# A graph network on one core: attention over windows with segmented maxima and one-hots broadcast from memory

## Chip, core and metric

The kernel runs on one core of a Trainium2 chip. The metric is the device time of one execution in microseconds (us). TensorE (PE in the rows) multiplies matrices, VectorE (DVE), ScalarE (ACT) and GpSimd (POOL) work on tensors, and SyncE (SP) mostly issues DMAs. PEclk in the rows is the clock granted to TensorE as a share of 2.4 GHz.

## What is computed

There are 6250 nodes with 128 features and 106250 directed edges: 100000 drawn ones and one from each node to itself, sorted by their target dst. The first layer smooths the features in ten steps (the last over a ReLU, a residual and a layer norm); the second is an attention in which every edge takes part twice, once at its src and once at its dst:

```python
def _appnp(x, src, dst, norm, n_nodes):
    h = x
    def step(xk, _):
        msg = norm[:, None] * xk[src]
        agg = jax.ops.segment_sum(msg, dst, num_segments=n_nodes)
        return ((1.0 - ALPHA) * agg + ALPHA * h, None)
    xK, _ = jax.lax.scan(step, x, None, length=K)
    return xK
...
seg = jnp.concatenate([edge_list[:, 0], edge_list[:, 1]])
s_node = node_emb @ w_n
s_edge = edge_emb @ w_e
raw = s_node[seg] + jnp.concatenate([s_edge, s_edge]) + b
score = jax.nn.leaky_relu(raw, negative_slope=0.2)
m = jax.ops.segment_max(score, seg, num_segments=n_nodes)
...
ex = jnp.exp(score - m[seg])
denom = jax.ops.segment_sum(ex, seg, num_segments=n_nodes)
...
agg = jax.ops.segment_sum(att[:, None] * ee2, seg, num_segments=n_nodes)
out = jax.nn.gelu(agg, approximate=False)
```

## The kernel before

The nodes are cut into 49 windows of 128. The phases follow each other: slots (a place for every edge in a list sorted by src), keys and the adjacency matrix (built as dense blocks by one-hots), the smoothing, the nodes' own scores and layer norm, the windows of the attention, and the output. Other branches exist for graphs that are too unevenly spread for this form; with these inputs they are not taken.

**Smoothing** (`steps`). A step has 49 visits, one for each window of outputs; a visit is 49 matmuls of 256 columns (L1023) into one of seven PSUM accumulators. Nine steps run here. SyncE loads the 49 blocks of the matrix for each visit, ScalarE scales half of the finished accumulator (L1044), VectorE combines the halves into the next step's features, and only then is the accumulator free. Beside it the edges' own rows (128 attributes and some numbers such as the score) are written into two lists in memory, sorted by dst and by src: in the first LIST_STEPS = 8 steps, seven chunks each. For a chunk SyncE fetches columns of 125 edges, VectorE fills in the numbers (`fill`: L921 sums products to the score), ScalarE stores the rows in order of dst (`keep_rows`), and GpSimd scatters them in order of src, one indirect DMA for each column (`scatter`, L945), then waits for all of the chunk before it frees the buffer. Chunks have 15 or 16 columns; 4 columns are left for the step after. Each engine has one queue in program order, so an engine's work for the list stands between its work for the smoothing. After the last step GpSimd drains and forms the largest score over all partitions (L1006).

**Windows** (`windows_phase`). For its 128 nodes a window holds 19 tiles of 128 edges sorted by dst (n = 0) and 19 sorted by src (n = 1). Its steps are:

- VectorE (`one_hot`): each edge's place within the window, L1558; its score lifted above zero, L1561; and two one-hots of 19 x 128 columns, L1565.
- ScalarE (`score_tiles`, L1629, for n = 0) and GpSimd (`spread`, L1686, for n = 1) multiply the one-hots with the lifted scores.
- TensorE (`turn`) transposes all 38 one-hots, which ScalarE copies back from PSUM, and all 38 score tiles, of which VectorE takes the maxima for each node (`maxima`, ten reductions, L1573).
- VectorE makes from these the table of each node's maximum and own score in three bf16 pieces (L1576 to L1585); TensorE looks it up for every edge by the turned one-hots (`look_up`, L1742).
- VectorE makes each edge's score minus its maximum (`weigh`, L1590 to L1598), ScalarE takes the exponent (L1651), and the one-hots are multiplied with the weights (`weighted_rows`, L1525): tiles of n = 0 on VectorE, of n = 1 on GpSimd.
- TensorE sums the rows of the edges by these weights (`sum_up`, L1751).

The helper `by_three` writes the loop over windows with three windows in its body, since most buffers exist three times. Window w + 1 is turned while w is weighed.

## Time and profile before

| | |
|---|---|
| time, median of 3 runs | 4380.15 us (4378.1 to 4385.61) |
| profiled execution: time, span | 4382.27 us, 4379.9 us |
| mean granted clock of TensorE | 0.946 |
| TensorE busy | 3722.5 us, 85% of the span |
| VectorE busy | 2672.2 us, 61% |
| GpSimd busy | 1598.6 us, 36% |
| ScalarE busy | 1200.6 us, 27% |
| adjacency, about | 195 to 623 us |
| smoothing, about | 651 to 3082 us |
| windows, about | 3184 to 4306 us |

The span is the time from the first to the last instruction that the profile shows; the execution's own time is 2.4 us longer. The busy shares are means over stages of very different make, so they don't tell by themselves which engine sets the time: that has to be read in each stage. Stages here are places on the span's axis, which begins at 0 with the first instruction.

### The profile page before, as it was taken

What the parts mean: (1) busy time and instruction counts of PE and PEld (TensorE: products, weight loads), DVE (VectorE), ACT (ScalarE), POOL (GpSimd) and SP (SyncE); (2) the same over time, 40 slices, a digit from 0 to 9 for tenths busy, and PEclk for the clock granted to TensorE, in tenths of its full rate; (3) what the DMA queues carried; (4) which work ended last, traced back from release to release, by engine and by line L of the source; (5) the groups of instructions that cost most, each with busy time, mean ns of one, the idle gap of its engine ahead of it and who ended that gap; (6) DMA issues with size and microseconds to landing.
All of it is one profiled execution on the core that took longest, in us unless ns stands there. A gap on an engine that the chain in (4) does not pass through costs nothing. (4 is left out here: it accounts for less than half of the span.)

```text
span 4379.9 us, 95462 instructions
## 1 busy us (share of the span) xinstructions
PE 3722.5 (85%) x35780; PEld 3359.7 (77%) x35780; DVE 2672.2 (61%) x4526; ACT 1200.6 (27%) x3009; POOL 1598.6 (36%) x989
## 2 busy tenths in 40 slices
PE   3199979969999999999999999999158888888882
PEld 3188868858888888888888888888147777777772
DVE  9588858983333333333333333333669999999996
ACT  8388850000000000000000000000044555555551
POOL 0300000005444445454444454544134444444441
PEclk9999989989999999999999999999578999999996
DMA  3066664447777777787777777876133222223330
GB/s 101 27 250 249 249 275 167 149 128 236 231 224 230 215 231 230 226 232 226 230 228 222 231 218 230 232 229 203 38 120 118 114 110 115 111 117 118 118 118 29
DMA packets 290431, 780.15 MB, mean 178 GB/s; under 512 B 65243, under 2 KB 182700, under 8 KB 269700
## 3 DMA queue, kind: packets, MB, share of 16 engines
q1 hardware_dynamic: 213082, 663.23, 47.1%
q0 software_dynamic: 68416, 58.37, 4.9%
q10 hardware_dynamic: 8786, 56.53, 3.4%
q8 instruction: 99, 1.62, 0.2%
q14 instruction: 48, 0.39, 0.0%
HBM read 543.47 MB, written 233.62 MB: 177 GB/s over the span
## 5 line engine op out<-in xcount | busy, mean ns | idle before, releaser
L1023 PE MATMUL z_ps<-v_pieces,space 128*128 128x256 f16 x21609 | 2375.2, 274 | 83.2 <-DVE v_pieces L1073 44.0
L1023 PEld LDWEIGHTS z_ps<-v_pieces,space 128*128 128x128 fp8e4 x21609 | 2120.3, 98 | 338.1 <-issue 86.2
L945 POOL DMA_INDIRECT edge_list_src<-stage,place x850 | 1014.6, 1194 | 1419.7 <-issue 829.9
L1066 DVE SCALAR_TENSOR_TENSOR v_z<-z_ps,k_keep,z_part 128x128 f32 (+1 forms) x441 | 154.4, 350 | 1178.5 <-ACT z_part L1044 1173.8
L1044 ACT ACTIVATE z_part<-z_ps,k_keep 128x128 f32<-128x128 f32 x441 | 161.8, 367 | 2302.6 <-PE z_ps L1023 1802.9
L1751 PE MATMUL w_ps_sum<-w_rows,w_weights 128*128 128x129 f32 x3724 | 440.5, 277 | 22.3 <-ACT v_total L1658 22.3
L1751 PEld LDWEIGHTS w_ps_sum<-w_rows,w_weights 128*128 128x128 f32 x3724 | 423.1, 191 | 33.8 <-ACT v_total L1658 33.8
L1686 POOL TENSOR_TENSOR w_scores<-w_hot,w_lifted 128x2432 f32<-128x2432 bf16 x49 | 208.4, 4254 | 522.1 <-DVE w_hot L1565 494.1
L1722 PE MATMUL w_ps_hot<-w_ident,w_hot 128*128 128x128 bf16 x1862 | 215.5, 245 | 204.5 <-ACT w_hot_turned L1644 177.9
L1629 ACT ACTIVATE w_scores<-w_hot,w_lifted 128x128 f32<-128x128 bf16 x931 | 288.1, 390 | 294.2 <-DVE w_hot L1565 294.2
L1731 PE MATMUL w_ps_max<-c_ident,w_scores 128*128 128x128 f32 x1862 | 343.8, 313 | 9.7 <-POOL w_scores L1686 8.4
L1722 PEld LDWEIGHTS w_ps_hot<-w_ident,w_hot 128*128 128x128 bf16 x1862 | 152.6, 109 | 255.6 <-ACT w_hot_turned L1644 222.0
L1525 POOL TENSOR_TENSOR w_weights<-w_hot,w_weight 128x2432 f32<-128x2432 bf16 x49 | 325.1, 6634 | 62.7 <-ACT w_weight L1651 51.6
L716 ACT ACTIVATE a_matrix<-a_ps 128x784 fp8e4<-128x784 f32 x392 | 322.5, 824 | 65.8 <-PE a_ps L676 39.8
L687 PE MATMUL a_psz<-v_pieces,a_matrix 128*128 128x256 f16 x2401 | 324.1, 272 | 9.1 <-issue 7.5
L1573 DVE TENSOR_REDUCE w_cand<-w_ps_max 128x1 f32<-128x512 f32 (+1 forms) x490 | 292.9, 659 | 23.1 <-PE w_ps_max L1731 21.9
L1644 ACT CAST w_hot_turned<-w_ps_hot 128x512 bf16<-128x512 f32 (+1 forms) x490 | 268.4, 558 | 59.8 <-PE w_ps_hot L1722 41.9
L1565 DVE TENSOR_TENSOR w_hot<-w_row,w_place 128x2432 bf16<-128x2432 bf16 x98 | 259.0, 2685 | 0.0
L687 PEld LDWEIGHTS a_psz<-v_pieces,a_matrix 128*128 128x128 fp8e4 x2401 | 226.2, 97 | 38.8 <-issue 19.3
L1731 PEld LDWEIGHTS w_ps_max<-c_ident,w_scores 128*128 128x128 f32 x1862 | 238.4, 165 | 10.5 <-POOL w_scores L1686 8.5
L676 PE MATMUL a_ps<-a_hot_col,a_hot_low 128*128 128x196 f16 x1568 | 201.9, 250 | 11.0 <-DVE a_hot_col L616 9.9
L1595 DVE TENSOR_TENSOR w_score<-w_edge_pair,w_rows 128x38 f32<-128x38 f32 x49 | 204.7, 4178 | 1.7
(262 smaller groups left out, 2482.2 us busy)
## 6 DMA issues: line engine op xcount, KB each, us to landing
space<-adjacency SPq DMA_DIRECT2D x441, 784.0 KB, 4.8
edge_list_src<-zeros SPq DMA_DIRECT2D x49, 1263.5 KB, 6.0
w_rows<-edge_list_dst SPq DMA_DIRECT2D x49, 1263.5 KB, 5.5
w_rows<-edge_list_src SPq DMA_DIRECT2D x49, 1263.5 KB, 8.0
edge_list_dst<-stage ACTq DMA_DIRECT2D x48, 872.8 KB
stage<-in_edge_attr_dram SPq DMA_DIRECT2D x48, 840.0 KB
adjacency<-a_matrix SPq DMA_DIRECT2D x49, 784.0 KB
edge_list_src<-stage,place POOLq DMA_INDIRECT x850
```

The lines of the kernel that those rows point to most:

```text
L687: m = eng.matmul(ps_step[r % 2], matrix[r % 3][:, w, :], pieces[0][:, w, :], start=w == 0, stop=w == W - 1)
L716: eng.activation(matrix[b][:, :, 4 * FINE * u:4 * FINE * (u + 1)] .rearrange("p w (k f) -> p k w f", f=2 * FINE), psum[(r * UNITS + u) % R ...
L945: eng.indirect_dma_start(k["list"][1], bass.IndirectOffsetOnAxis(ap=place[b][:, e:e + 1], axis=0), stage[b][:, e, :], None).then_inc(scatt ...
L1023: m = eng.matmul(out, matrix[b][:, w, :], pieces[par][:, w, :], start=w == 0, stop=w == W - 1)
L1525: eng.tensor_tensor(weights[:, first:end, :], hot[b][:, :, :, :].rearrange("p n t m -> p (n t) m")[:, first:end, :], weight[b][:, first:en ...
L1565: eng.tensor_tensor(hot[b][:, n, :, :], rowb[:, :].unsqueeze(1).broadcast_to([P, CAP, P]), place[:, n, :].unsqueeze(2).broadcast_to([P, CA ...
L1573: eng.tensor_reduce(cand[:, g:g + 1], ps_max[g % RING][:, 0:(end - t) * P], X, ALU.max).then_inc(max_read, 1)
L1629: m = eng.activation(scores[:, n, i, :], hot[b][:, n, i, :], ACT.Copy, scale=lifted[b][:, n, i:i + 1])
L1644: eng.copy(hot_turned[:, n, t:end, :].rearrange("p t n -> p (t n)"), ps_hot[g % 2][:, 0:(end - t) * P]).then_inc(hot_copied, 1)
L1722: m = eng.matmul(ps_hot[g % 2][:, (i - t) * P:(i - t + 1) * P], hot[b][:, n, i, :], identb[:, :], start=True, stop=True)
L1731: m = eng.transpose(ps_max[g % RING][:, (i - t) * P:(i - t + 1) * P], scores[:, n, i, :], c["ident"][:, :])
L1751: m = eng.matmul(ps_sum[:, 0:P + 1], weights[:, i, :], rows[b][:, i // CAP, i % CAP, 0:P + 1], start=i == 0, stop=i == 2 * CAP - 1)
```

## The change

**Maxima of dst.** The edge list sorted by dst holds a node's edges next to each other. The list is now built in six steps instead of eight (chunks of 20 and 21 columns, four left). Behind the last of these steps ScalarE writes the scores and the dst numbers of all edges to memory (`store_scores`), waits until both lists are complete, cuts from them in a loop one row of 2432 for each window, and loads the 49 rows into 49 partitions. In the next step VectorE forms a running maximum which starts anew wherever dst changes (`segment_maxima`), ScalarE stores it (`save_maxima`), and GpSimd gathers for each node the value at its last edge, 49 indirect DMAs (the positions `node_end` come from four operations of VectorE and one matmul in the slots phase).

**Maxima of src.** VectorE takes the maximum over the 19 score tiles elementwise, w_highest; one transpose on TensorE and one reduction give the maxima of the nodes.

**Turned one-hots.** The places are written to memory in bf16, read back broadcast to all partitions (two DMAs of 128 x 2560 for a window, on SyncE's queue), and compared with the partition's number on VectorE (`turn`). The transposes and ScalarE's copies of them are gone.

**Rows and weights.** Each kind of rows has its own buffers (four for src) and is loaded one or two windows ahead. Only src has a full one-hot, of 20 x 128 and laid out in pairs. Weighted tiles are no longer products of a one-hot: each is one compare and multiply with two scalars, w_place and w_weight, 15 of them on ScalarE by the src one-hot and 23 on VectorE (`weigh`, from BY_ACT = 15). GpSimd has no work in the windows. TensorE's sums are split in four parts between the transpose and the look-ups (EARLY = 6, MIDDLE_TILES = 14). The loop now has twelve windows in its body.

**Around it.** ones_e is a broadcast constant. The semaphores of the first two phases are cleared, with a barrier of all engines. Buffers of the smoothing are shared with the new maxima.

```diff
-        LIST_STEPS = STEPS - 2
+        LIST_STEPS = STEPS - 4
...
+            for par in range(2):
+                if between[par]:
+                    between[par](eng)
+                one_step(LIST_STEPS + 1 + par, par, lambda half, u, size: None)
+
+        def store_scores(eng):
+
+            eng.wait_ge(edge_scored, 1)
+            for n, tile in enumerate((count, k["end1"][0])):
+                flat = k["scores"][n:n + 1, :].squeeze(0)
+                for lo, hi in s.PARTS:
+                    eng.dma_start(flat[lo * s.ET:hi * s.ET].rearrange("(p t) -> p t", t=s.ET),
+                                  tile[lo:hi, :]).then_inc(seg_stored, 16)
+                eng.dma_start(flat[s.edges:s.edges + s.TAIL * s.ET].rearrange("(p t) -> p t", t=s.ET),
+                              k["end1"][0][0:s.TAIL, :]).then_inc(seg_stored, 16)
+            all_rowed(eng)
+            eng.wait_ge(freed, 2 + ALL_CHUNKS)
+            eng.wait_ge(seg_stored, 16 * 2 * (len(s.PARTS) + 1))
+            with eng.Fori(0, W) as w:
+                begin = eng.value_load(k["begin"][0:1, bass.ds(w, 1)], min_val=0, max_val=s.edges)
+                eng.dma_start(k["window_scores"][bass.ds(w, 1), :, :].squeeze(0),
+                              k["scores"][:, bass.ds(begin, s.WS)]).then_inc(seg_cut, 16)
+            eng.wait_ge(seg_cut, 16 * W)
+            eng.dma_start(staged[0:W, :, 0:s.WS], k["window_scores"]).then_inc(seg_loaded, 16)
+
+        def segment_maxima(eng):
+
+            ch = Chain(eng, seg_dve)
+            value, owner = staged[0:W, 0, 0:s.WS], staged[0:W, 1, 0:s.WS]
+            other = products[0:W, 0:s.WS]
+            eng.wait_ge(seg_loaded, 16)
+            ch.add(eng.memset(other[:, 0:1], 0.0))
+            ch.link(eng.tensor_tensor(other[:, 1:s.WS], owner[:, 1:s.WS], owner[:, 0:s.WS - 1], ALU.not_equal))
+            ch.link(eng.tensor_scalar(other, other, -BIG, None, ALU.mult))
+            eng.tensor_tensor_scan(owner, other, value, -BIG, ALU.add, ALU.max).then_inc(seg_ready, 1)
+
+        def save_maxima(eng):
+
+            eng.wait_ge(seg_ready, 1)
+            eng.dma_start(k["window_maxima"].rearrange("(w e) a -> w (e a)", w=W),
+                          staged[0:W, 1, 0:s.WS]).then_inc(seg_saved, 16)
...
-            eng.tensor_reduce(now[:, :, SCORE], product[:, 0:size, :], X, ALU.add).then_inc(filled, 1)
-            eng.wait_ge(filled, n + 1)
-            ch.link(eng.tensor_reduce(chunk_most[:, :], now[:, :, SCORE], X, ALU.max, apply_absolute_value=True))
+            ch.link(eng.tensor_reduce(count[cols], product[:, 0:size, :], X, ALU.add))
+            eng.tensor_scalar(now[:, :, SCORE], count[cols], 0.0, None, ALU.add).then_inc(filled, 1)
+            ch.link(eng.tensor_reduce(chunk_most[:, :], count[cols], X, ALU.max, apply_absolute_value=True))
...
+            eng.wait_ge(seg_saved, 16)
+            for w in range(W):
+                eng.indirect_dma_start(v["best_dst"][:, w:w + 1], None, k["window_maxima"],
+                                       bass.IndirectOffsetOnAxis(ap=k["node_end"][:, w:w + 1], axis=0))\
+                   .then_inc(best_in, 16)
+            eng.wait_ge(best_in, 16 * W)
...
-                steps(eng, body, lambda *chunk: keep_rows(eng, *chunk))
+                steps(eng, body, lambda *chunk: keep_rows(eng, *chunk), between=(store_scores, save_maxima))
...
-                steps(eng, body, lambda *chunk: fill(eng, *chunk), lambda: finish_slots(eng))
+                steps(eng, body, lambda *chunk: fill(eng, *chunk), lambda: finish_slots(eng),
+                      (lambda eng: eng.drain().then_inc(edge_scored, 1), segment_maxima))
...
+            ch.link(eng.tensor_scalar(mean[:, :], k["deg0"][:, :], 0.0, -BIG, ALU.is_equal, ALU.mult))
+            ch.add(eng.tensor_tensor(v["best_dst"][:, :], v["best_dst"][:, :], mean[:, :], ALU.add))
...
+                def load_src(a):
+                    eng.wait_ge(multiplied, a.j + 1)
+                    eng.dma_start(rows[SRC_][a.ring(4)][:, :, :].rearrange("p q f -> p (q f)"),
+                                  listed[bass.ds(a.j, 1), :, :].squeeze(0)).then_inc(loaded[SRC_][a.ring(4)], 16)
+
...
+                def store_places(n, a):
+                    eng.wait_ge(placed[n], a.j + 1)
+                    eng.dma_start(bounce[n][bass.ds(a.j, 1), :, :].squeeze(0),
+                                  place16[n][a.ring(len(place16[n]))][:, :]).then_inc(bounced[n], 16)
+
+                def spread_places(n, a):
+                    eng.wait_ge(bounced[n], 16 * (a.j + 1))
+                    eng.wait_ge(looked[n], a.j + 1)
+                    row = bounce[n][bass.ds(a.j, 1), :, :].rearrange("w p t -> w (p t)").broadcast_to([P, P * CP])
+                    eng.dma_start(turned[n][:, :, :].rearrange("p e t -> p (e t)"), row).then_inc(spread[n], 16)
...
+                def body(a, two=True, one=True):
+                    if two:
+                        load_src(a.plus(2))
+                    if one:
+                        load_dst(a.plus(1))
+                        spread_places(SRC_, a.plus(1))
+                    if two:
+                        store_places(SRC_, a.plus(2))
+                    if one:
+                        store_places(DST, a.plus(1))
+                        spread_places(DST, a.plus(1))
...
+                def one_hot(a):
+
+                    r = rows[SRC_][a.ring(4)]
+                    eng.tensor_scalar(lifted[a.ring(2)][:, :], r[:, :, SCORE], k["lift"][:, 0:1], None, ALU.add)
+                    eng.wait_ge(placed[SRC_], a.j + 1)
+                    eng.wait_ge(by_act, BY_ACT * (a.j + 1))
+                    eng.tensor_tensor(hot[a.ring(3)][:, :, :, :],
+                                      rows2[:, :, :].unsqueeze(1).broadcast_to([P, CP // 2, P, 2]),
+                                      place16[SRC_][a.ring(2)][:, :].rearrange("p (t i) -> p t i", i=2).unsqueeze(2)
+                                      .broadcast_to([P, CP // 2, P, 2]), ALU.is_equal).then_inc(hots, 1)
...
+                def highest_of(a):
+
+                    eng.wait_ge(scored, a.j + 1)
+                    eng.tensor_reduce(highest[:, :], scores[:, :, :].rearrange("p t n -> p n t"), X,
+                                      ALU.max).then_inc(reduced, 1)
+
+                def turn(n, a):
+
+                    eng.wait_ge(spread[n], 16 * (a.j + 1))
+                    t = turned[n][:, :, :]
+                    eng.tensor_scalar(t, t, c["col"][:, 0:1], None, ALU.is_equal).then_inc(turns[n], 1)
...
+                def weigh(a):
+
+                    eng.wait_ge(weighed, a.j + 1)
+                    eng.wait_ge(multiplied, 4 + a.j)
+                    for t in range(BY_ACT, 2 * CAP):
+                        n, q = (SRC_, t) if t < CAP else (DST, t - CAP)
+                        eng.tensor_scalar(weights[:, t, :], rowb[:, :],
+                                          place[n][a.ring(len(place[n]))][:, q:q + 1],
+                                          weight[a.ring(2)][:, t:t + 1], ALU.is_equal, ALU.mult).then_inc(by_dve, 1)
...
+                def body(a, before=True, now=True, one=True, two=True):
+                    if now:
+                        highest_of(a)
+                        turn(SRC_, a)
+                        table(a)
+                    if before:
+                        weigh(a.plus(-1))
+                    if now:
+                        turn(DST, a)
+                    if two:
+                        name_places(SRC_, a.plus(2))
+                        one_hot(a.plus(2))
+                    if one:
+                        name_places(DST, a.plus(1))
+                    if now:
+                        score_edges(a)
...
+                def body(a, before=True, two_before=True, now=True, one=True):
+                    if before:
+                        weigh(a.plus(-1))
+                    if two_before:
+                        take_sums(a.plus(-2))
+                    if one:
+                        score_tiles(a.plus(1))
+                    if now:
+                        exponent(a)
...
+                def body(a, before=True, now=True):
+                    if before:
+                        sum_up(a.plus(-1), 0, EARLY)
+                    if now:
+                        eng.wait_ge(reduced, a.j + 2)
+                        eng.transpose(ps_max[:, 0:P], highest[:, :], c["ident"][:, :]).then_inc(flat, 1)
+                    if before:
+                        sum_up(a.plus(-1), EARLY, BY_ACT)
+                    if now:
+                        look_up(SRC_, a)
+                    if before:
+                        sum_up(a.plus(-1), BY_ACT, BY_ACT + MIDDLE_TILES)
+                    if now:
+                        look_up(DST, a)
+                    if before:
+                        sum_up(a.plus(-1), BY_ACT + MIDDLE_TILES, 2 * CAP)
...
+                nc.clear_and_free_semaphores(spent)
+                nc.all_engine_barrier()
```

How the instructions move is shown at three places. The first is ScalarE's queue where the list is complete. Before, its last chunk is stored behind the scaling of the eighth step, and the phase goes on:

```order
L1043 REGISTER_ALU
L1044 ACTIVATE z_part<-z_ps,k_keep 128x128 x7
L853 REGISTER_ALU
L853 COMPARE_AND_BRANCH
L931 DMA edge_list_dst<-stage 112x266
L931 DMA edge_list_dst<-stage 13x266
L1040 UNCONDITIONAL_BRANCH
```

And the same queue now; L899 to L904 are the loop over windows and the load of what it cut, and L1113 behind it is the scaling of the next step:

```order
L894 DMA edge_scores<-k_dst 3x850
L899 UNCONDITIONAL_BRANCH
L899 ISA
L900 TENSOR_LOAD k_begin
L900 ISA x2
L901 ISA
L901 DMA window_scores<-edge_scores 2x2432
L899 REGISTER_ALU
L899 COMPARE_AND_BRANCH
L904 DMA stage<-window_scores 49x2x2432
L862 UNCONDITIONAL_BRANCH
L862 ISA
```

A loop of 49 windows stands on ScalarE ahead of the scaling of the step after the list. The second place is VectorE in one window of the attention. Before:

```order
L1558 TENSOR_SCALAR w_place<-w_rows,k_first_node 128x19 x2
L1561 TENSOR_SCALAR w_lifted<-w_rows,k_lift 128x19 x2
L92 REGISTER_ALU
L1565 TENSOR_TENSOR w_hot<-w_row,w_place 128x2432 x2
L1590 TENSOR_REDUCE w_edge_pair<-w_ps_pair 128x76
L1593 REGISTER_ALU
L1595 TENSOR_TENSOR w_score<-w_edge_pair,w_rows 128x38
L92 REGISTER_ALU
L1596 SCALAR_TENSOR_TENSOR w_score<-w_score 128x38
L92 REGISTER_ALU
L1598 TENSOR_TENSOR w_score<-w_score,w_edge_pair 128x38
L1601 ISA
```

Now VectorE's queue goes, from the last piece of the table on, through the turned one-hot of dst, the one-hot and places of coming windows, and the scores (w_turned is what the broadcast filled, _s and _d are src and dst):

```order
L1728 TENSOR_TENSOR w_pieces<-w_best,w_pieces 128x1
L1710 TENSOR_SCALAR w_turned_d<-w_turned_d,c_col 128x2560
L1685 TENSOR_SCALAR w_place_s<-w_rows_s,k_first_node 128x19
L1687 CAST w_place_s<-w_place_s 128x19
L1692 TENSOR_SCALAR w_lifted<-w_rows_s,k_lift 128x19
L1695 TENSOR_TENSOR w_hot<-w_row,w_place_s 128x2560
L1685 TENSOR_SCALAR w_place_d<-w_rows_d,k_first_node 128x19
L1687 CAST w_place_d<-w_place_d 128x19
L1747 TENSOR_REDUCE w_edge_pair<-w_ps_pair 128x76
L1751 TENSOR_TENSOR w_score<-w_edge_pair,w_rows_s 128x19
```

One one-hot is left of two, and a compare of the turned places has come in ahead of it; this piece is of the first window, and in the loop the weightings of the window before stand between L1728 and L1710, as in this piece:

```order
L1728 TENSOR_TENSOR w_pieces<-w_best,w_pieces 128x1
L1737 TENSOR_SCALAR w_weights<-w_row,w_place_s,w_weight 128x128 x4
L1737 TENSOR_SCALAR w_weights<-w_row,w_place_d,w_weight 128x128 x19
L1710 TENSOR_SCALAR w_turned_d<-w_turned_d,c_col 128x2560
L1681 ISA
```

The 23 weightings are single instructions there. The third place is TensorE in the windows. Before, ahead of the sums stand the last of the transposes of one-hots (L1722) and scores (L1731):

```order
L1722 MATMUL w_ps_hot<-w_ident,w_hot 128x128 x3
L1731 MATMUL w_ps_max<-c_ident,w_scores 128x128 x3
L1751 MATMUL w_ps_sum<-w_rows,w_weights 128x129 x19
L1737 ISA
L1742 MATMUL w_ps_pair<-w_pieces,w_hot_turned 128x6 x38
L1751 MATMUL w_ps_sum<-w_rows,w_weights 128x129 x19
```

And now, at the first look-ups (L1854), in the midst of the sums:

```order
L1867 MATMUL w_ps_sum<-w_rows_s,w_weights 128x129
L1854 MATMUL w_ps_pair<-w_pieces,w_turned_s 128x6 x19
L1865 ISA
L1867 MATMUL w_ps_sum<-w_rows_s,w_weights 128x129
L1865 REGISTER_ALU
```

The look-ups stand in two halves among the sums, and the transposes are gone but for one of 128 x 128.

## Rows read from the trace of the kernel before

**Rows 1.** Busy time by stage: us, then PE, PEld, DVE, ACT, POOL, PEclk, DMA, GB/s.

```profile
953.00:3082.00 2129.00, 2109.80 (x19208) 1884.25 (x19208) 767.28 (x2020) 143.54 (x392) 1012.20 (x848) 0.99 0.77 224
...
3184.00:4306.00 1122.00, 892.05 (x9310) 828.04 (x9310) 1021.35 (x1473) 556.79 (x1570) 533.53 (x98) 0.90 0.29 113
```

**Rows 2.** Timeline of VectorE in one window: start, duration, engine, line, operation.

```profile
3801.10 5.28 DVE L1565 TENSOR_TENSOR w_hot<-w_row,w_place 128x2432 bf16<-128x2432 bf16 x2
...
3806.73 4.26 DVE L1595 TENSOR_TENSOR w_score<-w_edge_pair,w_rows 128x38 f32<-128x38 f32 x1
...
3821.23 0.15 DVE L1577 TENSOR_REDUCE w_best<-w_cand 128x1 f32<-128x10 f32 x1
3821.42 0.27 DVE L1578 TENSOR_SCALAR w_best<-w_best,k_lift,w_pair 128x1 f32<-128x1 f32 x1
3821.73 0.16 DVE L1580 SCALAR_TENSOR_TENSOR w_pair<-w_best 128x1 f32<-128x1 f32 x1
```

**Rows 3.** Costliest groups of the page, those of the windows.

```profile
L1751 PE MATMUL w_ps_sum<-w_rows,w_weights 128*128 128x129 f32 x3724 | 440.5, 277 | 22.3 <-ACT v_total L1658 22.3
...
L1686 POOL TENSOR_TENSOR w_scores<-w_hot,w_lifted 128x2432 f32<-128x2432 bf16 x49 | 208.4, 4254 | 522.1 <-DVE w_hot L1565 494.1
...
L1629 ACT ACTIVATE w_scores<-w_hot,w_lifted 128x128 f32<-128x128 bf16 x931 | 288.1, 390 | 294.2 <-DVE w_hot L1565 294.2
...
L1573 DVE TENSOR_REDUCE w_cand<-w_ps_max 128x1 f32<-128x512 f32 (+1 forms) x490 | 292.9, 659 | 23.1 <-PE w_ps_max L1731 21.9
```

**Rows 4.** Groups of VectorE by line and shape: busy us, mean ns, idle before.

```profile
L616 DVE TENSOR_TENSOR a_hot_col<-a_cols,k_code_t 128x3136 f16<-128x3136 f16 x98 | 174.9, 1785 | 0.0
...
L880 DVE TENSOR_TENSOR_SCAN count<-ones_e,k_first_s,same 125x850 f32<-125x850 bf16 x49 | 97.5, 1989 | 5.4
...
L876 DVE TENSOR_SCALAR same<-k_win_src,k_wcol 125x850 bf16<-125x850 f16 x49 | 21.6, 441 | 0.0
...
L1561 DVE TENSOR_SCALAR w_lifted<-w_rows,k_lift 128x19 f32<-128x19 f32 x98 | 18.3, 229 | 0.0
...
L921 DVE TENSOR_REDUCE stage<-product 125x16 f32<-125x2048 f32 x8 | 18.3, 2288 | 0.3
```

**Rows 5.** Timeline of VectorE at the start of the kernel.

```profile
5.36 0.28 DVE L262 TENSOR_SCALAR c_ident<-c_row,c_col 128x128 f16<-128x128 f32 x1
5.56 0.28 DVE L263 TENSOR_SCALAR c_before<-c_row,c_col 128x128 f32<-128x128 f32 x1
```

**Rows 6.** Timeline of TensorE, the look-ups of one window.

```profile
3846.92 1.09 PE L1742 MATMUL w_ps_pair<-w_pieces,w_hot_turned 128*128 128x6 bf16 x38
```

**Rows 7.** Busy time in stretches of 2 us of one window.

```profile
3856.00:3858.00 2.00, 0.84 (x8) 0.60 (x8) 1.60 (x2) 1.93 (x7) 1.44 (x1) 1.00 1.00 425
...
3860.00:3862.00 2.00, 2.00 (x14) 1.93 (x13) 1.99 (x4) 1.30 (x3) 2.00 (x1) 0.50 0.15 61
3862.00:3864.00 2.00, 2.00 (x25) 1.93 (x23) 1.66 (x3) 1.27 (x4) 1.24 (x1) 0.93 0.00 0
```

**Rows 8.** Timeline of GpSimd, scatters of two chunks.

```profile
1001.21 1.19 POOL L945 DMA_INDIRECT edge_list_src<-stage,place  x1 [5.99 <-DVE stage L921]
...
1549.33 1.19 POOL L945 DMA_INDIRECT edge_list_src<-stage,place  x1 [5.04 <-issue]
1550.83 1.19 POOL L945 DMA_INDIRECT edge_list_src<-stage,place  x1 [0.30 <-issue]
```

**Rows 9.** Timeline of SyncE's queue (SPq), loads of two windows.

```profile
3187.74 0.34 SPq L1537 DMA_DIRECT2D w_rows<-edge_list_dst  x1
3188.26 0.33 SPq L1538 DMA_DIRECT2D w_rows<-edge_list_src  x1
3189.51 0.33 SPq L1537 DMA_DIRECT2D w_rows<-edge_list_dst  x1
```

**Rows 10.** Timelines of TensorE and GpSimd at the end of the smoothing.

```profile
3028.77 53.11 PE L1023 MATMUL z_ps<-v_pieces,space 128*128 128x256 f16 x485
...
3100.69 0.38 POOL L1006 PARTITION_ALL_REDUCE all_most_score<-most_score  x1 [12.24 <-issue]
```

## Prediction: the time after the change

> **What bounds the kernel now.** I read the busy time by stage first [rows 1]. The stretch 953 to 3082 us is the smoothing: TensorE is busy 2109.8 of 2129 us at a clock of 0.99, and nothing that this change does makes its matmuls fewer. The attention over windows takes 3184 to 4306 us, 1122 us for 49 windows or 22.9 us each, and there VectorE is the busiest engine: 1021.35 us, 91%, with TensorE at 892 us. The reader is to see in [rows 2] what a window of VectorE holds: two one-hots of 2432 elements in 5.28 us, and an addition of 38 numbers that lasts 4.26 us, which is long only because GpSimd holds a multiplication of the same length, 4254 ns, beside it [rows 3]. The sums of all maxima there are 490 reductions of 659 ns on the mean [rows 3]. So VectorE bounds this stage, partly by GpSimd, and TensorE the stage before.
>
> **The change in the attention.** Removed from VectorE per window: 10 reductions, one of the two one-hots, the weighting of the dst half by itself, the 4.26 us wait. Removed from TensorE: 38 transposes of one-hots and 38 of scores. What VectorE gets, by its order now:
> - the running maximum over 19 tiles, 2432 elements, at the 2288 ns for 2048 of L921 [rows 4]: 2.7 us.
> - two compares of 2560 16-bit elements against the partition's number. L876 needs 441 ns for 850 and L1561 229 ns for 19 [rows 4], so about 0.22 us and 0.26 ns an element: 0.9 us each, 1.8 us.
> - one one-hot of 2560, laid out in pairs as L616 is (3136 in 1785 ns [rows 4]): 1.5 us. At the rate of L1565, 2.64 us for 2432, it would be 2.8 us; I take L616, whose layout it has.
> - 23 weightings of 128 elements with two scalars from memory. Compares of that size with one such scalar start 0.20 us apart [rows 5]; with two scalars a single element takes 0.27 us [rows 2] against 0.23 us with one [rows 4]. I take 0.25 us, 5.8 us in all. Bounds: 0.20 us (4.6 us), and 0.40 us, if each runs at one element a cycle and hides nothing (9.3 us).
> - nine small chained operations for the node's table at 0.19 to 0.31 us from start to start [rows 2]: 2.0 us; names and lifts, five: 1.0 us; the scores of the edges, six with a first of 0.39 us: 1.4 us, now without GpSimd beside them.
> The sum is 16.2 us. Register work and short waits come on top; I put 0.6 us: 16.8 us a window. With the bounds it is 15.2 to 21 us.
>
> The Trainium skill ("VectorE: DVE Perf Modes", the perf-mode tier table) says that a scalar operation with source and result in SBUF runs at two elements a cycle in fp32 and that only 16-bit on both sides doubles it again. No row here has a bf16 source and an fp32 result; by that rule a weighting would be near the middle value, and by one element a cycle it would be 0.07 us more, 75 us for all 1127.
>
> The others must fit in 16.8 us. ScalarE: 19 score tiles and 15 weightings at 0.31 us (288.1 us for 931 [rows 3]), 10.5 us, with the copies and the exponent some 11.2 us, after which it waits. TensorE: 76 passes at 0.118 us (440.5 for 3724 [rows 3]), 9.0 us, look-ups 1.1 us [rows 6], one transpose: 10.4 us. DMA: a window now moves 2.6 MB of rows and twice 0.66 MB of broadcast places, 3.9 MB at the 425 GB/s of [rows 7]: 9.2 us. The rows of the next dst window are issued about 1 us into a window and needed 14 us into it; they land after some 11. The broadcast of src places is issued at 6.5 us and needed at 19.5. All that is hidden, with 3 us of cover for the rows; were it gone, every microsecond late costs 48. The start takes about 25 us (two transfers before the first compare) and the last weights and sums 9: 25 + 48 x 16.8 + 9 = 840 us, 282 less than 1122.
>
> **The change in the smoothing.** The edge list is now built in six steps instead of eight, in chunks of 20 and 21 columns instead of 15 and 16. GpSimd issues a column each 1.49 us (1.19 and 0.30), now and then with a pause of 5.04 us, and once it went on 5.99 us after its last issue, so landing takes less than that [rows 8]. A chunk of 20 is 29.9 + 5 + about 2, 37 us, and one comes each 7 windows of 5.38 us (2109.8 us for 19208 matmuls, 49 each [rows 1]), 37.7 us. It fits, barely, and two chunks of slack stand behind it: nothing.
>
> Between the list's last step and the next, ScalarE has to store the scores, wait for GpSimd's last columns, and cut 49 windows, and its scaling, for which VectorE and in the end TensorE's seven accumulators wait, is queued behind that. Let E be the end of the list's last step on TensorE. The last large chunk is filled 29 us before E and its 21 columns take 31 us and up to 7 us more, then 4 columns take 8: the loop begins at about E + 15 (12 to 22). An iteration is a load of a register, address arithmetic, one DMA and a branch. On SP the pair of a load and two DMAs repeats each 1.77 us, a second DMA being 0.52 us of it [rows 9]: 1.25 us, with a branch and a new loop turn about 1.7 us. So 49 take 83 us; with the landing of the last and one issue, ScalarE is back at E + 101. TensorE starts the next step at E + 2 and has seven accumulators, 37.7 us: it stands from E + 40 to E + 102, 62 us, and restarts at half clock, 2 us more. +64 us. Bounds of an iteration: 1.2 us (+39) and 2.6 us (+108), if the issue itself takes a microsecond more.
>
> In the step after, VectorE makes the running maximum: two passes of 2432 (2.7 and 1.5 us) and a scan, 1989 ns for 850 [rows 4], 5.7 us: 10 us, covered by the seven accumulators (without them +10). Then GpSimd gathers 49 columns at 1.49 us, 73 us within a step of 264. Nothing on the path.
>
> **At its end** the smoothing gets shorter: TensorE was done at 3081.9, but the reduction over partitions came at 3100.69, after GpSimd had waited 12.24 us for nothing shown [rows 10]; the last columns, their landing and its drains stood ahead. Now its list is long done and VectorE's last update ends 2 us behind TensorE: -17 us (bounds: 0 and -17). Four small operations, a matmul, and clearing of semaphores with a barrier: +4 us (1 to 8).
>
> **Sum**, against the profiled execution's 4382.3 us (span 4379.9, and 2.4 around it), which is 2 us above the median of 4380.15: 4382 - 282 + 64 - 17 + 4 = 4151, less those 2: about **4150 us**.
>
> **Rivals.**
> 1. *Another wait takes VectorE's place in the attention, 19.5 us a window.* For it: TensorE now idles twice a window, about 3.1 us before the second look-ups and 2 us at the turn, and [rows 7] shows such a place: busy 0.84 of 2 us at 3856 to 3858, at 1.00 of 2.4 GHz, then 0.50 at 3860 to 3862. At 1.2 GHz the first six sums and the transpose come 1 us late, and each late broadcast adds. Against: a slow TensorE is a fully busy one and the clock is back at 3862. 4150 + 48 x 2.7 = 4280 us.
> 2. *TensorE stays at 1.2 GHz*: 10.4 us become 20.8, and with its waits 21.8 us a window; 4390 us, no change. The Trainium skill ("TensorE: Matmul & The Clock Gate", HAM oscillation) warns of idle gaps inside a loop that bring this about every round; in these rows the slow part is about 4 us of 22.9.
> 3. *Slower: GpSimd does not keep up with the larger chunks.* If landing or pauses grow so that a chunk takes 45 us instead of 37, all 42 chunks wait 7.5 us: +315, 4465 us. It decides from 5.5 us a chunk (230 / 42). For it: the 98% use; against: the pauses come once in some 35 columns, not per chunk.
> 4. *The cut costs little or the weightings do*: 4150 - 75 = 4075 us, or below.
> 5. *The change does not relieve VectorE* because the parts it gained cost as much: needs 22.9 us a window, beyond my upper bound.
>
> **Numbers.** Chances: my forecast with its bounds, 4075 to 4230, 0.66; below it 0.08; rival 1, 0.14; a longer cut, up to 4300, 0.04; rival 2, 0.03; rival 3 or another slower one, 0.05. The range 4070 to 4275 leaves out no more than 2 in 10. A measurement of this kernel tells 0.2%, 9 us, from no change: faster 0.92, same 0.02, slower 0.06.
>
> **What would show it.** VectorE above 95% busy in the attention with a period near 16.8 us, the weighting's starts 0.25 us apart; no idle time there ended by a DMA. One gap of some 60 us in TensorE's row near 2600 us, where the list's last step is over, ended by ScalarE and VectorE; scatter chunks that start right behind VectorE's fills; the partition reduction 2 us behind the last update. Wrong if rows or places end VectorE's waits, if TensorE's clock is under 0.8 in the attention, or if the steps of the list exceed 267 us.

## Result and the profile after

The changed kernel takes 4275.56 us (median of 4 runs, 4269.24 to 4276.77) against 4382.88 us: a ratio of 0.975, with a 95% interval of 0.974 to 0.977. It is faster, as forecast, but by 107 us and not by the 230 of the forecast 4150 us, and it lies 0.6 us above the range. The profiled execution has a span of 4267.4 us, 112.5 less than before.

The busy time by stage, first the smoothing, then the attention; the rows answer to [rows 1]:

```profile
956.00:3216.00 2260.00, 2116.52 (x19208) 1887.40 (x19206) 762.59 (x1963) 140.20 (x392) 1123.68 (x899) 0.97 0.68 212
3308.00:4191.00 883.00, 671.41 (x5635) 642.76 (x5635) 822.35 (x2313) 516.14 (x1814) 0.00 (x0) 0.85 0.59 218
```

The attention fell from 1121 to 882 us. VectorE is busy 93% of it, by 822 us instead of 1021: it still bounds the stage, with less work. The smoothing has the same 19208 matmuls but takes 131 us more. Most of that is one place in TensorE's timeline:

```profile
2565.93 39.27 PE L1092 MATMUL z_ps<-v_pieces,space 128*128 128x256 f16 x343 [2.24 <-DVE v_pieces L1143]
2722.34 227.11 PE L1092 MATMUL z_ps<-v_pieces,space 128*128 128x256 f16 x2058 [117.14 <-issue]
```

343 matmuls are seven accumulators; then TensorE stands 117 us. ScalarE's timeline of the same time says why:

```profile
2571.90 2.09 ACTq L894 DMA_DIRECT2D edge_scores<-k_dst  x1
2594.70 123.97 ACTq L901 DMA_DIRECT2D window_scores<-edge_scores  x49
2720.03 0.92 ACTq L904 DMA_DIRECT2D stage<-window_scores  x1
2721.34 1.91 ACT L1113 ACTIVATE z_part<-z_ps,k_keep 128x128 f32<-128x128 f32 x7 [157.24 <-issue]
```

The loop's first transfer is issued 29 us after the step begins. With its first and last turn and the wait for its landings the loop lasts 127 us (2.56 us a turn), and the seven scalings come right behind it. TensorE resumes a microsecond after the first of them. Earlier, in the list's fourth step, the smoothing also waits for blocks of its matrix, once in every two chunks:

```profile
1835.91 76.72 PE L1092 MATMUL z_ps<-v_pieces,space 128*128 128x256 f16 x686 [2.63 <-DMA space<-adjacency]
1913.90 75.05 PE L1092 MATMUL z_ps<-v_pieces,space 128*128 128x256 f16 x686 [1.27 <-DMA space<-adjacency]
1991.46 8.78 PE L1092 MATMUL z_ps<-v_pieces,space 128*128 128x256 f16 x79 [2.52 <-DMA space<-adjacency]
```

And SyncE, which issues these blocks, waits ahead of them. First the row of the changed kernel from the waits of SyncE between 1700 and 2000 us (engine, line and what it waited for: us, times, the longest), then that of the kernel before:

```profile
SPq L962 <- POOLq L1012: 170.7, 7, 26.4
```

```profile
SPq L899 <- POOLq L949: 2.5, 2, 1.9
```

L962 is the wait for a free buffer in `fetch`, which GpSimd's scatter gives back at L1012. Before, it hardly waited. The end of the smoothing is as forecast: TensorE's last matmul ends at 3215.4, and

```profile
3219.79 0.38 POOL L1075 PARTITION_ALL_REDUCE all_most_score<-most_score  x1 [192.00 <-DVEq L1193]
```

comes 4.4 us behind it instead of 18.8 [rows 10]. VectorE in one window of the attention, from one maximum to the next, 17.43 us:

```profile
3801.32 4.34 DVE L1703 TENSOR_REDUCE w_highest<-w_scores 128x128 f32<-128x2432 f32 x1
3805.58 0.88 DVE L1710 TENSOR_SCALAR w_turned_s<-w_turned_s,c_col 128x2560 bf16<-128x2560 bf16 x1
3806.37 0.29 DVE L1717 TENSOR_REDUCE w_best<-w_ps_max 128x1 f32<-128x128 f32 x1
...
3808.40 1.12 DVE L1737 TENSOR_SCALAR w_weights<-w_row,w_place_s,w_weight 128x128 f32<-128x128 bf16 x4
3809.43 4.96 DVE L1737 TENSOR_SCALAR w_weights<-w_row,w_place_d,w_weight 128x128 f32<-128x128 bf16 x19
3814.30 0.89 DVE L1710 TENSOR_SCALAR w_turned_d<-w_turned_d,c_col 128x2560 bf16<-128x2560 bf16 x1
3815.09 0.23 DVE L1685 TENSOR_SCALAR w_place_s<-w_rows_s,k_first_node 128x19 f32<-128x19 f32 x1
...
3815.67 1.49 DVE L1695 TENSOR_TENSOR w_hot<-w_row,w_place_s 128x2560 bf16<-128x2560 bf16 x1
3817.08 0.23 DVE L1685 TENSOR_SCALAR w_place_d<-w_rows_d,k_first_node 128x19 f32<-128x19 f32 x1
...
3817.43 0.39 DVE L1747 TENSOR_REDUCE w_edge_pair<-w_ps_pair 128x76 f32<-128x228 f32 x1
...
3818.75 4.34 DVE L1703 TENSOR_REDUCE w_highest<-w_scores 128x128 f32<-128x2432 f32 x1
```

No row has an idle time ahead of it: nothing makes VectorE wait here, neither DMA nor TensorE. The one long piece that was priced short is L1703. Four of the 48 periods are 2 to 3 us longer, two at each of the two places where the loop's body starts anew. In the first of such a pair VectorE starts its maximum late, with no releaser in the trace:

```profile
3550.20 4.28 DVE L1703 TENSOR_REDUCE w_highest<-w_scores 128x128 f32<-128x2432 f32 x1 [3.02 <-issue]
```

In the second it is ScalarE that stands without a releaser, ahead of its weightings. TensorE waits for these with its first sums, its transpose stands behind them, and VectorE waits for the transpose:

```profile
3570.88 4.49 ACT L1806 ACTIVATE w_weights<-w_hot,w_weight 128x128 f32<-128x128 bf16 x15 [2.95 <-issue]
```

```profile
3574.53 0.29 DVE L1717 TENSOR_REDUCE w_best<-w_ps_max 128x1 f32<-128x128 f32 x1 [1.94 <-PE w_ps_max L1879]
```

The difference of the spans splits up as follows (the places are starts and ends of rows in both traces): up to the first visit beside the list +2.5; up to the step after the list +11.0; from there to TensorE's last matmul +119.9; to the partition reduction -14.4; to the first operation of the attention +5.0; the attention -238.9; the output +2.3. Sum -112.6 us. The second of these terms varies from trace to trace: between the same two places the other nine traces with the list in six steps (all of them in the experiments below) take 9 to 20 us more than the kernel before, this one 11.0.

### The profile page after: what moved, and what is told of

It is laid out like the page before. It is cut to its first block and busy times, and to the rows that moved or that the text cites. A ratio compares the mean times of both kernels' runs of the same rounds, so it can differ in the third digit from the quotient of the medians.

```text
span 4267.4 us, 89111 instructions
## 1 busy us (share of the span) xinstructions
PE 3508.5 (82%) x32107; PEld 3178.1 (74%) x32107; DVE 2467.4 (58%) x5307; ACT 1156.4 (27%) x3255; POOL 1174.4 (28%) x940
## 5 line engine op out<-in xcount | busy, mean ns | idle before, releaser
L1113 ACT ACTIVATE z_part<-z_ps,k_keep 128x128 f32<-128x128 f32 x441 | 158.2, 367 | 2434.6 <-PE z_ps L1092 1810.8
L1867 PE MATMUL w_ps_sum<-w_rows_d,w_weights 128*128 128x129 f32 x1862 | 291.9, 325 | 0.0
L1867 PE MATMUL w_ps_sum<-w_rows_s,w_weights 128*128 128x129 f32 x1862 | 273.1, 304 | 22.1 <-ACT w_weights L1806 21.7
L1798 ACT ACTIVATE w_scores<-w_hot,w_lifted 128x128 f32<-128x128 bf16 x931 | 277.6, 393 | 16.3 <-DVE w_highest L1703 9.7
L1867 PEld LDWEIGHTS w_ps_sum<-w_rows_d,w_weights 128*128 128x128 f32 x1862 | 278.8, 238 | 0.0
L1867 PEld LDWEIGHTS w_ps_sum<-w_rows_s,w_weights 128*128 128x128 f32 x1862 | 257.6, 217 | 25.5 <-ACT w_weights L1806 25.3
L1737 DVE TENSOR_SCALAR w_weights<-w_row,w_place_d,w_weight 128x128 f32<-128x128 bf16 x931 | 243.0, 346 | 0.0
L1806 ACT ACTIVATE w_weights<-w_hot,w_weight 128x128 f32<-128x128 bf16 x735 | 220.2, 388 | 7.8 <-issue 6.2
L1703 DVE TENSOR_REDUCE w_highest<-w_scores 128x128 f32<-128x2432 f32 x49 | 211.8, 4322 | 5.9 <-issue 5.9
L632 DVE TENSOR_TENSOR a_hot_col<-a_cols,k_code_t 128x3136 f16<-128x3136 f16 x98 | 174.9, 1785 | 0.0
L692 PEld LDWEIGHTS a_ps<-a_hot_col,a_hot_low 128*128 128x128 f16 x1568 | 146.6, 98 | 21.7 <-DVE a_hot_col L632 11.2
L1143 DVE TENSOR_TENSOR v_pieces<-v_z,v_pieces (+1 forms) x441 | 129.8, 294 | 56.4 <-DVE v_pieces L1141 0.4
```

Source lines behind the costliest of these rows:

```text
L632: eng.tensor_tensor(hot_col[:, i, :, :, :, :].rearrange("p a w f i -> p a (w f) i"), cols2[:, :, :].unsqueeze(1).broadcast_to([P, PAIRS, F ...
L692: m = eng.matmul(out[:, :, e * FINE:(e + 1) * FINE], hot_low[:, i, a + bank, :, e], hot_col[:, i, a + bank, :, :, e], start=True, stop=True)
L1113: eng.activation(part[b][:, :], psum[b][:, P:2 * P], ACT.Copy, scale=k["keep"][:, bass.ds(j, 1)]).then_inc(scaled, 1)
L1703: eng.tensor_reduce(highest[:, :], scores[:, :, :].rearrange("p t n -> p n t"), X, ALU.max).then_inc(reduced, 1)
L1737: eng.tensor_scalar(weights[:, t, :], rowb[:, :], place[n][a.ring(len(place[n]))][:, q:q + 1], weight[a.ring(2)][:, t:t + 1], ALU.is_equal ...
L1798: m = eng.activation(scores[:, t, :], hot[a.ring(3)][:, t // 2, :, t % 2], ACT.Copy, scale=lifted[a.ring(2)][:, t:t + 1])
```

## Experiments

All are timed against the kernel before on the same chip. The first four undo or alter one thing of the changed kernel, which took 4275.56 us. A "period" is the time from one maximum of VectorE (L1703) to the next.

**1. The cut on GpSimd.**

```diff
             edge_chunks(eng, lambda *chunk: scatter(eng, *chunk))
+            store_scores(eng)
             eng.wait_ge(seg_saved, 16)
...
-                steps(eng, body, lambda *chunk: keep_rows(eng, *chunk), between=(store_scores, save_maxima))
+                steps(eng, body, lambda *chunk: keep_rows(eng, *chunk), between=(None, save_maxima))
```

> The changed kernel with the storing of the scores and the loop that cuts 49 windows on GpSimd's queue instead of ScalarE's. Theory A: TensorE's idle 117 us after 2605 us is nothing but ScalarE's queue, in which the loop (127 us) stands ahead of the scaling. Then the gap goes wholly, with the 2 us of half clock behind it: 4275 - 119 = about 4156 us, and the loop hides beside the next step, which lasts 264 us, even at 3 us an iteration on GpSimd. Rival B: the cuts' transfers themselves hold up the matrix blocks, or VectorE waits for the maxima a step later: a gap of 40 us or more stays, 4200 us or above.

Measured: 4153.76 us (4150.31 to 4160.51), ratio 0.949 (0.947 to 0.950). 122 us less than with the loop on ScalarE: theory A. TensorE's timeline has no gap in the step any more, and GpSimd's shows the loop beside it:

```profile
2568.42 263.94 PE L1093 MATMUL z_ps<-v_pieces,space 128*128 128x256 f16 x2401 [1.95 <-DVE v_pieces L1143]
```

```profile
2608.15 0.52 POOL L901 DMA_DIRECT2D window_scores<-edge_scores  x1 [6.28 <-issue]
2609.73 0.50 POOL L901 DMA_DIRECT2D window_scores<-edge_scores  x1 [1.05 <-issue]
2611.29 0.51 POOL L901 DMA_DIRECT2D window_scores<-edge_scores  x1 [1.06 <-issue]
```

A turn takes 1.56 us here, against 2.56 on ScalarE. The expectation had allowed 3 us.

**2. Nineteen weightings on ScalarE.**

```diff
-        BY_ACT = CAP * 4 // 5
+        BY_ACT = CAP
```

> The changed kernel with 19 weightings on ScalarE and 19 on VectorE instead of 15 and 23. Theory A: VectorE alone sets the window's 17.4 us. Four weightings of 0.26 us go: 16.4 us a window, 48 x 1.06 = 51 us, about 4225 us. Rival B: ScalarE with TensorE's second half of the sums sets it (ScalarE 13.7 us busy becomes 14.9, and its chain of exponent, weightings, copies and scores becomes 12.1 us long): less than 20 us gained, 4255 us or above.

Measured: 4230.25 us (4227.41 to 4231.73), ratio 0.966 (0.964 to 0.967), 45 less. The period in the loop is 16.25 to 16.7 us but for the four long ones, and the attention by itself lasts 833 instead of 882 us, 50 less, as theory A has it with 51. The rest is the smoothing, in which nothing was altered and which ends 7 us later in this trace. VectorE's work sets the period, to within a few tenths of a microsecond.

**3. The tiles innermost.**

```diff
-        scores = sb("w_scores", [P, CAP, P], FP32)
+        scores = sb("w_scores", [P, P, CAP], FP32)
...
-                    eng.tensor_reduce(highest[:, :], scores[:, :, :].rearrange("p t n -> p n t"), X,
+                    eng.tensor_reduce(highest[:, :], scores[:, :, :], X,
...
-                        m = eng.activation(scores[:, t, :], hot[a.ring(3)][:, t // 2, :, t % 2], ACT.Copy,
+                        m = eng.activation(scores[:, :, t], hot[a.ring(3)][:, t // 2, :, t % 2], ACT.Copy,
```

> The changed kernel with the score tiles laid out so that the 19 values of a node stand next to each other; ScalarE then writes with a stride and VectorE's maximum reads without one. The maximum takes 4.3 us for 2432 elements, where I had priced 2.7. Theory A: the stride of 512 bytes in the read costs the 1.6 us: it falls to 2.7 us, 48 x 1.6 = 77 us, about 4198 us, if ScalarE's strided writes stay near 0.3 us (bound: 0.6 us makes ScalarE 19 us a window and the kernel slower). Rival B: what costs is a result for every 19 elements, whatever the layout: it stays at 4.3 us and the time at 4275 us.

Measured: 4213.05 us (4209.27 to 4217.61), ratio 0.962 (0.960 to 0.964), 63 less. The groups of ScalarE's score tiles and of VectorE's maximum in this kernel (busy us, mean ns; idle before, what ended it):

```profile
L1798 ACT ACTIVATE w_scores<-w_hot,w_lifted 128x128 f32<-128x128 bf16 x931 | 284.8, 521 | 11.5 <-DVE w_hot L1695 6.5 <-DVE w_highest L1703 4.9
...
L1703 DVE TENSOR_REDUCE w_highest<-w_scores 128x128 f32<-128x2432 f32 x49 | 131.3, 2679 | 5.8 <-issue 5.8
```

The maximum takes 2679 ns, which is the 2.7 us of the prediction; in the changed kernel its mean is 4322 ns. So the stride of the read costs 1.64 us in each window. ScalarE's strided writes cost almost nothing (284.8 us busy instead of 277.6). A part of the 79 us is lost again: the shortest period in the loop is 15.75 us, but windows of 16.5 to 17 stand between, in which VectorE waits for TensorE's transpose (13.2 us in ten windows between 3400 and 3800 us).

**4. No loop.**

```diff
-    CYCLE = 12
+    CYCLE = 24
```

With 24 there is less than two rounds to go, and the 46 windows are written out.

> The changed kernel with the windows of the attention written out instead of a loop with twelve in its body. In the loop VectorE's period is 17.42 us and in the windows behind it 17.13, and two windows per round of the loop are longer by 3.1 and 2.1 us (VectorE idle on issue). Theory A: both come from the loop (registers, jump to its start): 36 x 0.29 + 10.4 = about 21 us less, 4255 us. Rival B: written-out code must be fetched as well and the hiccups stay: 10 us less at most, 4265 us or above.

Measured: 4255.33 us (4249.24 to 4258.78), ratio 0.971 (0.970 to 0.973), 20 less. But for the first and the last the periods are 17.1 to 17.3 us and none is longer: theory A, both parts.

**5. All four together.**

> The changed kernel with all four edits of the first experiments together: the cut on GpSimd, 19 and 19 weightings, the 19 values of a node next to each other, no loop. Theory A: VectorE still sets the window; its period is 17.12 - 1.13 - 1.64 = 14.3 us. From the kernel with the cut on GpSimd (4153.8 us): 10 for the hiccups and 48 x (0.3 + 1.13 + 1.64) = 147 less, about 3997 us. Rival B: ScalarE (12.5 us of work, exponent to last score in one chain), TensorE (half clock at each gap) or the places' two transfers take over before that: 15.5 us a window, about 4055 us.

Measured: 4027.57 us (4025.04 to 4031.26), ratio 0.919 (0.917 to 0.920): the fastest version, and it beats both kernels. But it lies between theory A (3997 us) and rival B (4055 us): the periods are 14.44 us in some windows and 15.0 to 15.2 in the others, 14.8 on the mean, half a microsecond above theory A. Where VectorE waits, VectorE's timeline names the transpose, and TensorE's the weightings ahead of it:

```profile
3814.06 0.29 DVE L1717 TENSOR_REDUCE w_best<-w_ps_max 128x1 f32<-128x128 f32 x1 [0.59 <-PE w_ps_max L1879]
```

```profile
3810.94 2.92 PE L1867 MATMUL w_ps_sum<-w_rows_s,w_weights 128*128 128x129 f32 x12 [2.11 <-ACT w_weights L1806]
```

**6. The kernel before, with six list steps** (the edits that free the memory for it are left out here).

```diff
-        LIST_STEPS = STEPS - 2
+        LIST_STEPS = STEPS - 4
...
+            for par in range(2):
+                one_step(LIST_STEPS + 1 + par, par, lambda half, u, size: None)
...
```

> The kernel before with the list built in six steps, and nothing else of the change but the room in memory that it needs (own order shares the products' tile, the ones are a broadcast constant). Tests two terms of the sum: larger chunks at no cost, and the end of the smoothing 14 to 17 us shorter. Theory A: the larger chunks delay matrix blocks by about 10 us, as in the changed kernel (three waits for a matrix block in the fourth step of the list), and the end gives 14 back: 4382 - 4 = about 4378 us. Rival B: chunks cost nothing alone and the 10 us belong to the new transfers or semaphores: 4366 us. Rival C: GpSimd falls behind for good: 4400 us or above.

Measured: 4380.49 us (4376.43 to 4383.71), ratio 1.000 (0.999 to 1.001): no change, as theory A has it, since two parts cancel: the steps of the list take 17.6 us longer than before, and the end of the smoothing is 16.6 shorter. Its rows show both. Three waits of TensorE for matrix blocks, of 2.42, 3.84 and 4.27 us, stand in the same step as in the changed kernel, two of them here; SyncE waits for GpSimd's buffers (the waits between 1700 and 2000 us); and the reduction comes 2.2 us behind TensorE's last matmul (2834.15 and 262.27 us, so 3096.4) instead of 18.8:

```profile
1753.16 76.72 PE L1024 MATMUL z_ps<-v_pieces,space 128*128 128x256 f16 x686 [2.42 <-DMA space<-adjacency]
1833.72 152.41 PE L1024 MATMUL z_ps<-v_pieces,space 128*128 128x256 f16 x1372 [3.84 <-DMA space<-adjacency]
```

```profile
SPq L900 <- POOLq L950: 172.3, 7, 27.8
```

```profile
3098.59 0.38 POOL L1007 PARTITION_ALL_REDUCE all_most_score<-most_score  x1 [508.45 <-DVEq L1120]
```

**7. The kernel before, with a small product on GpSimd.**

```diff
-                    eng.tensor_tensor(scores[:, 1, :, :], hot[b][:, 1, :, :],
-                                      lifted[b][:, 1, :].unsqueeze(2).broadcast_to([P, CAP, P]),
+                    eng.tensor_tensor(scores[:, 1, 0:3, :], hot[b][:, 1, 0:3, :],
+                                      lifted[b][:, 1, 0:3].unsqueeze(2).broadcast_to([P, 3, P]),
...
+                eng.memset(scores[:, 1, :, :], 0.0)
```

> The kernel before with GpSimd multiplying 3 instead of 19 score tiles of src in each window (left out: the other 16 tiles, which stay zero). Theory A: VectorE's addition of 38 numbers lasts 4.26 us only because GpSimd's product of 4.25 us runs beside it. It falls under 1 us and the window, which VectorE sets, from 22.9 to about 19.5 us: 4382 - 49 x 3.4 = about 4215 us. Rival B: the addition is long for another reason and stays above 4 us: 4382 us.

Measured: 4198.22 us (4197.48 to 4199.72), ratio 0.958 (0.956 to 0.960). VectorE's addition of 38 numbers shrinks from 4.26 us [rows 2] to

```profile
3411.66 0.84 DVE L1595 TENSOR_TENSOR w_score<-w_edge_pair,w_rows 128x38 f32<-128x38 f32 x1
```

and the period (here from one pair of one-hots to the next) from 22.2 to 18.4 us, of which the addition is 3.4 us. (The 22.9 us of the prediction are the stage divided by 49, with its start and tail.) So GpSimd's product did hold VectorE. Most of the other 0.4 us was not traced; VectorE's waits for the score tiles' transposes, 3.2 us between 3400 and 3800 us before, are gone too. The Trainium skill ("SBUF — State Buffer", section on the two separate sides) says that VectorE and GpSimd share a pair of ports which one operation holds to its end while the other stands still. This run agrees: the same addition takes 4.26 us beside a product of 4.25 us, and 0.84 beside one of 0.83.

**8. Two cuts of one row** in each turn of ScalarE's loop, in the changed kernel.

```diff
-                eng.dma_start(k["window_scores"][bass.ds(w, 1), :, :].squeeze(0),
-                              k["scores"][:, bass.ds(begin, s.WS)]).then_inc(seg_cut, 16)
+                for n in range(2):
+                    eng.dma_start(k["window_scores"][bass.ds(w, 1), n:n + 1, :].squeeze(0),
+                                  k["scores"][n:n + 1, bass.ds(begin, s.WS)]).then_inc(seg_cut, 16)
...
```

> The changed kernel with two transfers of one row of 2432 in each turn of ScalarE's loop instead of one of two rows. A turn takes 2.55 us, of which the issue of the transfer is 1.10 us; I had priced 1.7 with 0.35 for the issue. Theory A: the issue costs by transfer: two take 2.2 us, a turn 3.7 us, and TensorE's gap grows by 49 x 1.15 = 56 us: about 4331 us. Rival B: it costs by row: two take 0.55 us each and the time stays near 4275 to 4285 us.

Measured: 4278.59 us (4275.09 to 4282.09), ratio 0.976 (0.974 to 0.978), the same as with one transfer of two rows. 98 transfers take as long as 49 did:

```profile
2609.37 125.11 ACTq L902 DMA_DIRECT2D window_scores<-edge_scores  x98
```

In this trace each issue lasts 0.55 us. The issue costs by row here, not by transfer: rival B. (TensorE's gap is 125.8 us in this trace, 9 more, mostly because the loop begins 7 us later within the step.)

**9 and 10. Two guesses on what holds the fastest version.** Number 9 has `EARLY = min(2, BY_ACT - 1)` instead of 6, so that the transpose stands behind two sums; number 10 calls `load_dst(a.plus(1))` ahead of `load_src(a.plus(2))`.

> The kernel with all four edits, and two instead of six sums ahead of the transpose of the maxima on TensorE. With all four, VectorE's period is 14.44 us in its shortest windows and 14.8 on the mean, and it stands 0.6 us in most of the longer ones for the transpose, which stands behind sums that wait for ScalarE's weightings. Theory A: that is the wait that took over: without it the mean comes to about 14.5 us, 15 us less in all, about 4012 us. Rival B: TensorE waits for the same weightings a little later and VectorE for the look-ups instead: 4022 us or above.

> The kernel with all four edits, with the rows of dst loaded ahead of those of src instead of behind them on SyncE's queue. Theory A: VectorE waits in one window here and there for the dst rows (0.5 us in all of 44 windows), so the transfers are still hidden and the time stays within 5 us of 4027 us. Rival B: the transfers take part in the 0.5 us that a window is longer than VectorE's own work: 10 us or more less.

Measured: 4038.5 us (4036.1 to 4047.09), ratio 0.922 (0.921 to 0.924), and 4079.04 us (4064.67 to 4080.49), ratio 0.930 (0.928 to 0.932). Both are slower than number 5, by 11 and 51 us. Number 9 came out as its rival B has it, number 10 as neither of its two. What VectorE waits for between 3400 and 3800 us, first in number 9, then in number 10:

```profile
DVE w_edge_pair L1747 <- PE w_ps_pair L1854: 17.5, 12, 1.7
```

```profile
DVE w_place_s L1686 <- DMA w_rows_s<-edge_list_src: 22.8, 19, 2.4
DVE w_best L1718 <- PE w_ps_max L1880: 12.3, 18, 1.6
```

In number 9 the wait for the transpose is gone and one for the look-ups has come: TensorE stands longer at each turn (63 us between 3400 and 3800 us for ScalarE and VectorE, 48 in number 5), and its look-ups come late by 1.5 us in every second or third window. In number 10 the src rows, now second in the queue, are late in 19 of some 26 windows. In the order of number 5 VectorE waits for no transfer in this stretch, so there they are still hidden, and what is left is its wait for the transpose. Of the two orders tried on SyncE's queue and the two places tried for the transpose, number 5 has the better of each; what would bring 14.4 us in every window stays open.

## Why the prediction was wrong

The mechanism was right in every large part: VectorE bounded the attention and still does, ScalarE's loop opened a gap in TensorE, the smoothing ends earlier. The sum was wrong by sizes, and the large errors go in one direction. Against the changed kernel's span the steps stand as follows.

- **"49 take 83 us", the cut +64 us: measured +119.9.** This is the step that failed most, by 56 us. Of it 42 are the turn, 2.56 us instead of 1.7: its issue takes 1.10 us, and not the 0.35 of a row transfer on SyncE [rows 9], and the load, registers and branch take the rest, 1.45. The price was taken from another engine's queue and another kind of transfer. A turn lies just inside its own upper bound of 2.6 us, but the term lies above the +108 that went with it. The other 14 are the start of the loop, 29 us behind the end of the list's last step instead of 15: GpSimd was late and began its last 21 columns 16 us ahead of that end, where the prediction had 29. Experiment 1 shows that the whole gap was the place of the loop: on GpSimd's queue the kernel comes to 4153.76 us.
- **The attention "840 us, 282 less": measured 882, 239 less.** Of the 42 us, 30 are the period, 17.42 instead of 16.8 us. In it the running maximum was 4.26 us from start to start instead of 2.7 (+1.6), priced at a row that reads without a stride, and all else together 0.9 us less than forecast: the compares 1.6 (1.8), the one-hot 1.4 (1.5), the weightings 5.90 (5.8), the table 2.0 (2.0), names, lifts and scores 2.2 (2.4), and none of the 0.6 us for registers. Some 11 us are the four long periods of the loop, which experiment 4 took away. The start and the tail are 8 us longer than the 34 forecast, and the first, the last and the written-out windows behind the loop (17.12 us) give 7 back. Experiment 3 shows the 1.6 us to be the stride of 512 bytes. The Trainium skill ("SBUF — State Buffer", the note in the section on the DMA port swizzle) says that neighbouring reads within 16 bytes run at full rate and that each step to a new line costs more, so four fp32 values are the widest step without a price. The trace agrees for VectorE's reads: 1.8 ns an element at 512 bytes, 1.1 ns without a stride; no run tries a step between them. ScalarE's writes with a step of 76 bytes, in experiment 3, cost 3% more busy time. That rule spoke against reading the tiles with this stride, and the prediction didn't weigh it.
- **The weighting at 0.25 us: measured 0.257** (3808.40 to 3814.30 for 23), near the middle value, as by the rule of the Trainium skill ("VectorE: DVE Perf Modes", the perf-mode tier table) that the prediction cites. ScalarE, TensorE and the transfers fitted into the window, as the sum had it.
- **"It fits, barely ... nothing": measured +11 us**, 17.6 in experiment 6, and 9 to 20 over all traces with six list steps. The larger chunks need more than GpSimd has. Its pauses were taken to come once in some 35 columns; in the list's fourth step it issues at most 12 columns in a row, and from 2.8 to 11.1 us pass from one start to the next where 1.49 us do otherwise (landings at a chunk's end included). SyncE then waits at the fetch of a chunk with matrix blocks queued behind. The step takes 277 us, above the 267 that the prediction named as a sign of being wrong. This is a small form of rival 3, seen also in experiment 6, which has nothing else of the change. That it is the fetch ahead of the blocks, and not the scatter's traffic, which delays them was read from the waits and not tried by itself.
- **The end of the smoothing -17: measured -14.4**, and -16.6 in experiment 6. **The small operations +4: measured +2.5**, and beside them 5.0 between the reduction and the attention and 2.3 in the output, which the sum did not have. What these 7 us are was not tried.
- **Rivals 1 and 2.** TensorE does fall to 1.2 GHz once in each window, as two slices of 2 us of one window of the changed kernel show (columns as in [rows 1]):

```profile
3806.00:3808.00 2.00, 2.00 (x19) 1.89 (x17) 1.62 (x8) 2.00 (x9) 0.00 (x0) 1.00 0.98 404
...
3816.00:3818.00 2.00, 2.00 (x18) 2.00 (x17) 1.93 (x6) 0.00 (x0) 0.00 (x0) 0.50 0.05 3
```

  Ahead of the first slice it had stood 1.5 us, and it runs at 2.4 GHz; ahead of the second it had stood 2.3 us and worked 0.6 us, and it runs at 1.2. The mean over the attention is 0.85. But TensorE's work stays under VectorE's, and the period does not move. The Trainium skill's warning of a clock that falls in every round ("TensorE: Matmul & The Clock Gate", HAM oscillation) holds here, without a price in this kernel.

With these sizes in place of the forecast ones, 4382.3 + 119.9 - 238.9 + 11.0 - 14.4 + 9.8 = 4270 us, the profiled execution's own time (4269.24 us, some 6 below the median). That this sum closes follows from how the sizes were read; what supports the account are the experiments: the gap (1, 8), the weightings (2), the stride (3), the loop's long periods (4), the larger chunks and the earlier end (6).

## What to carry to other kernels

Before a loop of DMAs is put between two stages, ask which engine has nothing queued behind it; the same 49 transfers cost about 120 us on ScalarE and left no gap on GpSimd. Price an operation at a row with the same layout as well as the same size, and a queue's turn at a row of the same queue. Where an engine's work fills 98% of its slot, price the day it does not fit: what stands behind it in another engine's queue is late by then.

## What the runs showed of the hardware

- The issue of a memory-to-memory transfer with an address from a register costs by row (or by what a row holds, which was not told apart): 1.10 us for two rows of 2432 fp32 and 0.55 for one, on ScalarE; on GpSimd the whole turn of two rows takes 1.56 us against 2.56.
- A reduction of fp32 values with a stride of 512 bytes takes 1.6 times as long as without (4322 and 2679 ns for 2432 elements). ScalarE writes with a stride of 76 bytes at nearly its usual rate (284.8 us busy for 931 tiles, 277.6 without).
- In a loop whose body holds twelve windows, VectorE and ScalarE each stand about 3 us without a releaser once at each new round, and the period grows by 2 to 3 us twice; a window takes 0.3 us more than the same windows written out. Written out, both are gone.
